# Lookup layer: maxima of the second halves in PSUM, no wait for the candidates on GpSimd, gelus ahead of each tile's seventh sigmoid

## Chip, cores and metric

One core of one Trainium2 chip runs the whole program. The metric is the device time of one execution in microseconds. The kernel before was timed three times: 1588.65, 1589.14 and 1590.52 us, median 1589.14.

## The reference, cut to what matters

Four layers, each an attention and a feed-forward part, over x of 8 x 256 tokens with 128 features, all in float32. The change touches one of them, the feed-forward part of layer 1, a lookup among 1024 reachable experts with product keys:

```python
q = (xn @ w_q.T).reshape(b, s, 2, NH, KD).transpose(2, 0, 1, 3, 4)   # NH = 8 heads, KD = 128
sim = jnp.einsum('pbnhd,hkpd->pbnhk', q, keys_p)                     # 2 halves x 8 heads x 32 keys
scores, idx = jax.lax.top_k(sim, K)                                  # K = 8
all_scores = scores[0][..., :, None] + scores[1][..., None, :]       # 64 sums per head
sc, pk = jax.lax.top_k(all_scores.reshape(b, s, NH, K * K), K)
hmid = jnp.einsum('bnd,bnhkd->bnhk', inputs, down[indices])
hmid = jax.nn.sigmoid(sc) * jax.nn.gelu(hmid, approximate=False)
return jnp.einsum('bnhk,bnhkd->bnd', hmid, up[indices])
```

The other seven parts (four attentions, three feed-forward parts) are the same in both kernels.

## The kernel before, in words

The kernel does not gather. For each of 16 tiles of 128 tokens it works on all 32 x 32 = 1024 experts densely, per head:

- *Similarities.* TensorE (`similar`, L1653) makes 16 x 32 similarities of a tile in bank 6; ScalarE copies them to SBUF (`copy_sims`, L1730). ScalarE also makes the input of that product (`inputs`, L1721). Both run two to three tiles ahead.
- *Sums.* GpSimd adds the first half's 32 similarities of a head to the second half's 32, 1024 sums per token (L1774), into a ring of four, `pairsum`. A sum may start when the mask four heads earlier is done, and the first of a tile also waits for the tile's candidates (L1768).
- *Sigmoids.* ScalarE takes the sigmoid of the 1024 sums (L1748) into PSUM: even heads in banks 0 and 1, odd heads in banks 2 and 3 (`sig_bank`). It waits for the sum and for the mask two heads earlier.
- *Threshold.* VectorE finds the 8 largest of each half of each head (`tops`, L1806: 16 maxima instructions), adds them in four bands to 20 candidates per head (`combine`, L1813: four additions), and takes the 8 largest of these (`bests`, L1823). The eighth is the threshold.
- *Mask.* VectorE keeps the sigmoids whose sum is at or over the threshold (`gated`, L1847).
- *Turn.* TensorE transposes the 8 blocks of 128 masked weights per head and adds up all heads in banks 4 and 5 (L1677).
- *Lower halves, gelus, product, output.* TensorE computes all 1024 expert inputs of a tile in two halves in banks 6 and 7 (`lower`, L1658), ScalarE takes their gelu (`lowered`, L1738), VectorE multiplies them by the summed weights (`mix`, L1832), TensorE multiplies by `up` (`upper`, L1667), VectorE adds the result to x (`add_tile`, L1837).

Each engine works off its own written order, tile by tile, the heads numbered 0 to 7. In the text the seventh sigmoid or mask is that of head 6, the eighth that of head 7. The orders, for tile i:

- ScalarE: sigmoids 0 to 7; behind sigmoid 1 the inputs of tile i+3, behind sigmoid 4 the copy of the similarities of tile i+2, behind sigmoid 6 both gelus of tile i+1 (L1753). Gelu and sigmoid need different tables, so there is a table load ahead of the gelus and one behind them.
- VectorE: masks 0 to 7; behind mask 0 the product of tile i-1 (it needs all eight turns of that tile); behind mask 4 the addition to x of tile i-1, then the maxima and the candidates of tile i+1; behind masks 5 and 6 four each of the maxima of the candidates.
- TensorE: turns 0 to 7; turn 0 waits for the product of tile i-1 (L1675); behind it the similarities of tile i+2 and the output product of tile i-1; behind turn 1 the first lower half of tile i+1 (once the similarities of tile i+2 have been copied out of bank 6), behind turn 2 the second (once tile i-1 is added to x, since bank 7 is shared).
- GpSimd: the eight sums, nothing else.

`steps1` (L1619) writes out the first and the last four tiles and loops over those between, four to a round. No DMA belongs to these steps. `own_wait` (L208) is a one-element memset that VectorE puts between an instruction and a later one of its own that uses the former's result or place.

Of the kernel before, what the change touches and what calls it, by code (L numbers as in the profile page):

```python
# [25 lines left out]
P = 128  # L26
# [63 lines left out]
def build(nc, w, out, layers):  # L90

    with ExitStack() as ctx:
        def sb(name, shape, dt=F32):
            return ctx.enter_context(nc.sbuf_tensor("sb_" + name, shape, dt))
# [16 lines left out]
        vhalf = sb("vhalf", [P, TILES])  # L111
        vbits = sb("vbits", [P, TILES], U32)
        c15 = sb("c15", [P, TILES])
        scratch = sb("scratch", [P, 2])
        rstd = sb("rstd", [P, TILES])
        ntmp = sb("ntmp", [P, TILES])

# [51 lines left out]
        bank = [psum[:, i * GROUP:(i + 1) * GROUP] for i in range(8)]  # L169
# [1170 lines left out]
PK_HEADS, NK, TOPK = 8, 32, 8  # L1340
# [6 lines left out]
def feed_forward(nc, ctx, sb, sem, S, w):  # L1347
# [24 lines left out]
    bn_a, bn_c = sb("bn_a", [P, 1]), sb("bn_c", [P, 1])  # L1372
    xbT = QT[:, 2, :].rearrange("p (a b) -> p a b", a=2)
    sims = OT[:].rearrange("p a b -> p (a b)").rearrange("p (g n) -> p g n", g=4)
    top = sb("top", [P, 2, 16, TOPK])
    combos = QT[:, 4, 0:PK_HEADS * CANDIDATES].rearrange("p (h n) -> p h n", h=PK_HEADS)
    best = sb("best", [P, 2, PK_HEADS, TOPK])
    pairsum = KM[:].rearrange("p a b c -> p (a b c)").rearrange("p (r n) -> p r n", r=4)
# [252 lines left out]
    def weight_bank(c):  # L1631

        return bank[4 + c // 4][:, (c % 4) * P:(c % 4 + 1) * P]

    def sig_bank(h):

        return psum[:, (h % 2) * 2 * GROUP:(h % 2 + 1) * 2 * GROUP]
# [71 lines left out]
    def scalar1(act, A):  # L1709
        weights_in(act, A)  # L1710
        act.wait_ge(ak_done, 1)
        act.activation(AK, bank[4][:], ACT.Copy).then_inc(ak_ready, 1)
        norm_scalar(act, A)
        prepare_scalar(act)
        act.wait_ge(bn_ready, 1)

        def inputs(first, i, t):

            if first > 1:
                act.wait_ge(sim_done, i - 1)  # L1720
            act.activation(xbT[:, t % 2, :], xnT_all[:, bass.ds(i * P, P)], ACT.Identity, bias=bn_c[:], scale=bn_a[:])\  # L1721
               .then_inc(xb_ready, 1)

        def copy_sims(first, i, t):
            act.wait_ge(sim_done, i + 1)
            if first > 3:

                act.wait_ge(top_done, 16 * (i - 3))
                act.wait_ge(gated_ready, PK_HEADS * (i - 3))
            act.activation(sims[:, t % 4, :], bank[6][:], ACT.Copy).then_inc(sims_ready, 1)  # L1730

        def lowered(first, i, t):

            for half_ in range(2):
                act.wait_ge(up_done[1], 2 * i + half_ + 1)
                if half_ == 0 and first > 1:
                    act.wait_ge(back_done[1], i - 1)
                act.activation(HG[:, t % 2, 4 * half_:4 * half_ + 4, :],  # L1738
                               bank[6 + half_][:].rearrange("p (c n) -> p c n", c=4), ACT.Gelu).then_inc(act_ready[1], 1)

        def step(first, last_, i, t):
            for h in range(PK_HEADS):
                n = PK_HEADS * i + h
                act.wait_ge(sum_ready, n + 1)
                if first > 0 or h >= 2:

                    act.wait_ge(gated_ready, n - 1)
                act.activation(sig_bank(h), pairsum[:, h % 4, :], ACT.Sigmoid).then_inc(sig_ready, 1)  # L1748
                if h == 1 and last_ > 2:
                    inputs(first + 3, i + 3, t + 3)  # L1750
                if h == 4 and last_ > 1:
                    copy_sims(first + 2, i + 2, t + 2)
                if h == 6 and last_ > 0:  # L1753
                    lowered(first + 1, i + 1, t + 1)

        inputs(0, 0, 0)
        inputs(1, 1, 1)
        copy_sims(0, 0, 0)
        inputs(2, 2, 2)
        copy_sims(1, 1, 1)  # L1760
        lowered(0, 0, 0)
        steps1(act, step)

    def pool1(pool, A):
        def step(first, last_, i, t):

            pool.wait_ge(sims_ready, i + 1)
            pool.wait_ge(combos_done, len(BANDS) * (i + 1))  # L1768
            s = sims[:, t % 4, :].rearrange("p (h q k) -> p h q k", h=PK_HEADS, q=2)
            for h in range(PK_HEADS):  # L1770
                if first > 0 or h >= 4:
                    pool.wait_ge(gated_ready, PK_HEADS * i + h - 3)
                dst = pairsum[:, h % 4, :].rearrange("p (i j) -> p i j", i=NK)
                pool.tensor_tensor(dst, s[:, h, 0, :].unsqueeze(2).broadcast_to([P, NK, NK]),  # L1774
                                   s[:, h, 1, :].unsqueeze(1).broadcast_to([P, NK, NK]), ALU.add)\
                    .then_inc(sum_ready, 1)

        steps1(pool, step)

    def vector1(dve, A, before_last):  # L1780
# [16 lines left out]
        dve.wait_ge(bn_step, 2)  # L1797
        dve.tensor_tensor(bn_c[:], beta[:], bn_c[:], ALU.subtract).then_inc(bn_ready, 1)

        def tops(i, t, lo, hi):  # L1800

            if lo == 0:
                dve.wait_ge(sims_ready, i + 1)
                S["own_wait"](dve)
            for n in range(lo, hi):
                dve.max(top[:, t % 2, n, :], sims[:, t % 4, n * NK:(n + 1) * NK]).then_inc(top_done, 1)  # L1806

        def combine(i, t):
            dve.wait_ge(top_done, 16 * i + 16)
            pair = top[:, t % 2].rearrange("p (h q) k -> p h q k", q=2)  # L1810
            for lo, hi, n, at in BANDS:
                dst = combos[:, :, at:at + (hi - lo) * n].rearrange("p h (a b) -> p h a b", b=n)
                dve.tensor_tensor(dst, pair[:, :, 0, lo:hi].unsqueeze(3).broadcast_to([P, PK_HEADS, hi - lo, n]),  # L1813
                                  pair[:, :, 1, 0:n].unsqueeze(2).broadcast_to([P, PK_HEADS, hi - lo, n]), ALU.add)\
                   .then_inc(combos_done, 1)

        def bests(i, t, lo, hi):
# [21 lines left out]
        def step(first, last_, i, t):  # L1839
            dve.wait_ge(best_done, PK_HEADS * i + PK_HEADS)  # L1840
            for h in range(PK_HEADS):
                n = PK_HEADS * i + h
                dve.wait_ge(sig_ready, n + 1)
                if first > 0 or h >= 4:
                    dve.wait_ge(wT_done, n - 3)

                dve.scalar_tensor_tensor(out=gated[:, h % 4, :], in0=pairsum[:, h % 4, :],  # L1847
                                         scalar=best[:, t % 2, h, TOPK - 1:TOPK], in1=sig_bank(h),
                                         op0=ALU.is_ge, op1=ALU.mult).then_inc(gated_ready, 1)
                if h == 0 and first > 0:  # L1850
                    mix(i - 1, t - 1)
                if h == 4:
                    if first > 0:
                        add_tile(i - 1)
                    if last_ > 0:
                        tops(i + 1, t + 1, 0, 16)
                        combine(i + 1, t + 1)
                if h == 5 and last_ > 0:
                    bests(i + 1, t + 1, 0, 4)
                if h == 6 and last_ > 0:  # L1860
                    bests(i + 1, t + 1, 4, 8)

        tops(0, 0, 0, 16)
        combine(0, 0)
        bests(0, 0, 0, PK_HEADS)
        steps1(dve, step)
        mix(TILES - 1, TPG - 1)
# [527 lines left out]
```

## Time and profile before

| | before |
|---|---|
| time of the profiled execution | 1589.48 us |
| its span | 1587.7 us |
| TensorE busy | 1408.0 us (89%) |
| VectorE busy | 1001.3 us (63%) |
| ScalarE busy | 910.4 us (57%) |
| GpSimd busy | 706.2 us (44%) |
| mean granted TensorE clock | 0.958 |
| lookup tiles, first sum to last mask | 553.20 to 805.22 us |

Busy times are shares of the whole span; the lookup tiles are about one sixth of it. In the chain of work that ended last, TensorE holds 68%, VectorE 12%, ScalarE 9% and GpSimd 4%. In the slices of the lookup layer GpSimd is busy for nine tenths or more, TensorE for seven to eight.

### The profile page before, as it was taken

How to read it: one execution, taken by the hardware profiler on the slowest of the kernel's cores; microseconds unless marked ns; L12 is line 12 of the kernel's file. 1: busy time of each engine (PE TensorE's matmuls, PEld its weight loads, DVE VectorE, ACT ScalarE, POOL GpSimd, SP SyncE). 2: the span in 40 equal slices, each digit the busy share in tenths (PEclk: the TensorE clock that was granted, in tenths of full speed). 3: DMA queues.
4: the chain of work that ended last, by engine and by line, in shares of the span. 5: the costliest groups of instructions: out<-in, count | busy, mean ns of one | idle time of the engine just before them, and what ended most of it. 6: DMA issues, size and time to landing. Idle time of an engine off the chain costs nothing.

```text
span 1587.7 us, 30115 instructions
## 1 busy us (share of the span) xinstructions
PE 1408.0 (89%) x9483; PEld 945.4 (60%) x9497; DVE 1001.3 (63%) x3372; ACT 910.4 (57%) x1883; POOL 706.2 (44%) x1068
## 2 busy tenths in 40 slices
PE   5998689999999678788878996999899999998998
PEld 2544357777777467677754553544477777775443
DVE  4563456767766589999955553444576676766444
ACT  3665356666666288787846664433376666664321
POOL 4441135554454399999953330000164444542300
PEclk9999799999999789999999998799999999999999
DMA  2007000000000000000000000000000000000000
GB/s 65 18 18 295 1 4 5 4 3 4 6 3 1 27 1 2 1 0 0 1 1 1 1 2 1 27 1 0 4 5 4 3 3 3 3 1 1 1 14 13
DMA packets 12666, 21.78 MB, mean 14 GB/s; under 512 B 3088, under 2 KB 9120, under 8 KB 11936
## 3 DMA queue, kind: packets, MB, share of 16 engines
q1 hardware_dynamic: 12576, 20.63, 3.7%
q8 instruction: 50, 0.82, 0.2%
q14 instruction: 40, 0.33, 0.1%
HBM read 19.58 MB, written 1.05 MB: 13 GB/s over the span
## 4 chain that ended last, share of the span: by engine, by line
PE 68%; DVE 12%; ACT 9%; issue 5%; POOL 4%; DVEq 0%; DMA 0%; ACTq 0%; SPq 0%; POOLq 0%
PE bank L934 7%; PE bank L969 7%; PE bank L947 6%; PE bank L900 4%; PE bank L921 4%; PE bank L1880 3%; PE bank L2119 3%; PE bank L901 3%; POOL sb_KM L1774 3%; PE bank L913 3%; DVE sb_both L1847 3%; PE bank L409 3%; PE bank L451 2%; ACT sb_KM L598 2%; ACT sb_both L598 2%
## 5 line engine op out<-in xcount | busy, mean ns | idle before, releaser
L1213 POOL TENSOR_TENSOR sb_both<-sb_both,sb_winv 128x512 f32<-128x512 f32 x256 | 260.8, 1040 | 293.2 <-DVE sb_winv L1143 293.2
L1036 ACT ACTIVATE sb_both<-sb_both,sb_wneg 128x256 f32<-128x256 f32 x512 | 253.1, 496 | 126.8 <-DVE sb_wneg L1137 126.8
L1774 POOL TENSOR_TENSOR sb_KM<-sb_OT 128x1024 f32<-128x1024 f32 x128 | 240.1, 1912 | 15.8 <-DVE sb_QT L1813 11.1
L1137 DVE CUSTOM_DVE_ANT_0 sb_both<-bank,sb_pen 128x256 f32<-128x256 f32 x512 | 182.1, 420 | 0.0
L1677 PE MATMUL bank<-sb_ident,sb_both 128*128 128x128 f32 x1024 | 137.0, 285 | 47.4 <-DVE sb_both L1847 25.1
L1296 POOL TENSOR_TENSOR sb_ntmp<-sb_rstd 128x2 f32<-128x2 f32 (+2 forms) x123 | 24.2, 196 | 340.2 <-DVE sb_rstd L218 333.8
L1847 DVE SCALAR_TENSOR_TENSOR sb_both<-sb_KM,sb_best,bank 128x1024 f32<-128x1024 f32 x128 | 158.4, 1273 | 17.9 <-ACT bank L1748 17.8
L1748 ACT ACTIVATE bank<-sb_KM 128x1024 f32<-128x1024 f32 x128 | 130.0, 1024 | 44.9 <-DVE sb_both L1847 31.1
L1677 PEld LDWEIGHTS bank<-sb_ident,sb_both 128*128 128x128 f32 x1024 | 118.5, 147 | 59.8 <-DVE sb_both L1847 33.5
L947 PE MATMUL bank<-sb_ident,sb_both 128*128 128x128 f32 x1024 | 134.3, 274 | 8.7 <-DVE sb_QT L1150 5.9
L947 PEld LDWEIGHTS bank<-sb_ident,sb_both 128*128 128x128 f32 x1024 | 118.5, 141 | 27.6 <-issue 13.1
L969 PE MATMUL bank<-sb_QT,sb_VP 128*64 128x256 f32 x1024 | 126.1, 389 | 3.2 <-DVE sb_QT L1150 1.6
L934 PE MATMUL bank<-sb_KM 64*128 64x256 f32 x1024 | 127.8, 389 | 0.0
L1150 DVE COPY sb_QT<-bank 128x512 f32<-128x512 f32 x128 | 87.9, 687 | 41.5 <-PE bank L947 40.0
L934 PEld LDWEIGHTS bank<-sb_KM 64*128 64x128 f32 x1024 | 93.6, 186 | 19.2 <-issue 7.6
L969 PEld LDWEIGHTS bank<-sb_QT,sb_VP 128*64 128x64 f32 x1024 | 69.3, 137 | 51.4 <-issue 21.9
L1036 ACT ACTIVATION_READ_ACCUMULATOR sb_both<-sb_both,sb_wneg 128x1 f32 x512 | 96.0, 187 | 0.0
L1046 ACT ACTIVATE sb_QT<-bank 128x512 f32<-128x512 f32 x128 | 75.2, 587 | 29.3 <-PE bank L947 29.3
L692 DVE TENSOR_REDUCE sb_VP<-bank 128x4 f32<-128x1024 f32 (+1 forms) x48 | 58.7, 1223 | 39.2 <-PE bank L415 39.0
L583 ACT ACTIVATE sb_xnT_all<-bank 128x1024 f32<-128x1024 f32 x48 | 49.0, 1022 | 54.8 <-PE bank L415 54.8
L1027 ACT ACTIVATE sb_KM<-bank 128x512 f32<-128x512 f32 x64 | 38.2, 597 | 59.1 <-PE bank L901 58.9
L1107 DVE COPY sb_KM<-bank 128x512 f32<-128x512 f32 x64 | 44.1, 689 | 40.2 <-PE bank L901 40.2
(282 smaller groups left out, 2748.5 us busy)
## 6 DMA issues: line engine op xcount, KB each, us to landing
sb_ctxT_in<-in_ctxT SPq DMA_DIRECT2D x24, 128.0 KB, 2.3
sb_F<-in_F SPq DMA_DIRECT2D x2, 1024.0 KB
sb_XO<-in_ctx SPq DMA_DIRECT2D x8, 128.0 KB, 2.0
sb_WKQ<-in_WKQ SPq DMA_DIRECT2D x1, 1024.0 KB, 9.0
sb_W1ALL<-in_ctxT SPq DMA_DIRECT2D x1, 1024.0 KB, 4.8
sb_xn_all<-in_keymask SPq DMA_DIRECT2D x1, 1024.0 KB, 4.8
out_x<-sb_x SPq DMA_DIRECT2D x4, 256.0 KB, 2.3
sb_x<-in_x SPq DMA_DIRECT2D x1, 896.0 KB, 5.0
```

Source lines behind the costliest of these rows:

```text
L934: last = pe.matmul(s[:, h, i, :], QK[rows, t, 0, i * P:(i + 1) * P], QK[rows, t, 1, :], start=True, stop=True)
L947: last = pe.transpose(bank[4 + i][:, n * P:(n + 1) * P], PRW[:, t % 4, h, i, kt * P:(kt + 1) * P], ident[:])
L969: last = pe.matmul(bank[6][rows, (t % 2) * SEQ:(t % 2 + 1) * SEQ], VW[:, kt, (2 * t + h) * 64:(2 * t + h + 1) * 64], PTW[:, t % 2, h, kt, ...
L1036: last = act.activation(p, p, ACT.Exp, scale=-1.0, bias=wneg[:, t % 4, h, i:i + 1], accum_out=wsum[:, t % 4, h, i:i + 1])
L1046: act.activation(PTW[:, t % 2, :, :, P:2 * P], bank[5][:].rearrange("p (h i q) -> p h i q", h=2, i=TPB), ACT.Copy).then_inc(w_pt[1], 1)
L1137: dve.tensor_tensor_reduce(PRW[:, t % 4, h, i, :], s[:, h, i, :], mask, -1.0, BIG, ALU.add, ALU.min, wneg[:, t % 4, h, i:i + 1]).then_inc( ...
L1150: dve.tensor_copy(PTW[:, t % 2, :, :, 0:P], bank[4][:].rearrange("p (h i q) -> p h i q", h=2, i=TPB))\
L1213: pool.tensor_tensor(p, p, winv[:, t % 4, :, i:i + 1].broadcast_to([P, 2, SEQ]), ALU.mult).then_inc(w_norm, 1)
L1677: last = pe.matmul(weight_bank(c), gated[:, h % 4, c * P:(c + 1) * P], ident[:], is_transpose=True, start=(h == 0 and c % 4 == 0), stop=(h ...
L1748: act.activation(sig_bank(h), pairsum[:, h % 4, :], ACT.Sigmoid).then_inc(sig_ready, 1)
L1774: pool.tensor_tensor(dst, s[:, h, 0, :].unsqueeze(2).broadcast_to([P, NK, NK]), s[:, h, 1, :].unsqueeze(1).broadcast_to([P, NK, NK]), ALU. ...
L1847: dve.scalar_tensor_tensor(out=gated[:, h % 4, :], in0=pairsum[:, h % 4, :], scalar=best[:, t % 2, h, TOPK - 1:TOPK], in1=sig_bank(h), op0 ...
```

## The change

- Only the first halves' maxima go to `top` in SBUF. The second halves' maxima go to the first 64 columns of a PSUM bank, `second_tops(home)`: bank 2 for tile 0, bank 0 for all others. `tops` therefore does eight maxima to SBUF, then (for bank 0) waits for the fifth mask of the tile before and writes a memset, then does eight maxima to PSUM. The four additions of `combine` take one input from PSUM and one from SBUF.
- GpSimd's wait for the candidates is gone.
- Since bank 0 is also the place of the sigmoids of even heads, the seventh sigmoid of a tile waits until the candidates of the next tile are made. In tile 0 the second sigmoid waits for tile 0's own.
- The two gelus of the next tile, and with them both table loads, stand ahead of the seventh sigmoid in place of behind it.

```diff
--- before.py
+++ after.py
@@ -111,7 +111,7 @@
         vhalf = sb("vhalf", [P, TILES])
         vbits = sb("vbits", [P, TILES], U32)
         c15 = sb("c15", [P, TILES])
-        scratch = sb("scratch", [P, 2])
+        scratch = sb("scratch", [P, 4])
         rstd = sb("rstd", [P, TILES])
         ntmp = sb("ntmp", [P, TILES])
 
@@ -1372,7 +1372,7 @@
     bn_a, bn_c = sb("bn_a", [P, 1]), sb("bn_c", [P, 1])
     xbT = QT[:, 2, :].rearrange("p (a b) -> p a b", a=2)
     sims = OT[:].rearrange("p a b -> p (a b)").rearrange("p (g n) -> p g n", g=4)
-    top = sb("top", [P, 2, 16, TOPK])
+    top = sb("top", [P, 2, PK_HEADS, TOPK])
     combos = QT[:, 4, 0:PK_HEADS * CANDIDATES].rearrange("p (h n) -> p h n", h=PK_HEADS)
     best = sb("best", [P, 2, PK_HEADS, TOPK])
     pairsum = KM[:].rearrange("p a b c -> p (a b c)").rearrange("p (r n) -> p r n", r=4)
@@ -1632,6 +1632,10 @@
 
         return bank[4 + c // 4][:, (c % 4) * P:(c % 4 + 1) * P]
 
+    def second_tops(home):
+
+        return bank[home][:, 0:PK_HEADS * TOPK].rearrange("p (h k) -> p h k", h=PK_HEADS)
+
     def sig_bank(h):
 
         return psum[:, (h % 2) * 2 * GROUP:(h % 2 + 1) * 2 * GROUP]
@@ -1741,17 +1745,21 @@
         def step(first, last_, i, t):
             for h in range(PK_HEADS):
                 n = PK_HEADS * i + h
+                if h == 6 and last_ > 0:
+                    lowered(first + 1, i + 1, t + 1)
                 act.wait_ge(sum_ready, n + 1)
                 if first > 0 or h >= 2:
 
                     act.wait_ge(gated_ready, n - 1)
+                if first == 0 and h == 1:
+                    act.wait_ge(combos_done, len(BANDS))
+                if h == 6 and last_ > 0:
+                    act.wait_ge(combos_done, len(BANDS) * (i + 2))
                 act.activation(sig_bank(h), pairsum[:, h % 4, :], ACT.Sigmoid).then_inc(sig_ready, 1)
                 if h == 1 and last_ > 2:
                     inputs(first + 3, i + 3, t + 3)
                 if h == 4 and last_ > 1:
                     copy_sims(first + 2, i + 2, t + 2)
-                if h == 6 and last_ > 0:
-                    lowered(first + 1, i + 1, t + 1)
 
         inputs(0, 0, 0)
         inputs(1, 1, 1)
@@ -1765,7 +1773,6 @@
         def step(first, last_, i, t):
 
             pool.wait_ge(sims_ready, i + 1)
-            pool.wait_ge(combos_done, len(BANDS) * (i + 1))
             s = sims[:, t % 4, :].rearrange("p (h q k) -> p h q k", h=PK_HEADS, q=2)
             for h in range(PK_HEADS):
                 if first > 0 or h >= 4:
@@ -1797,21 +1804,26 @@
         dve.wait_ge(bn_step, 2)
         dve.tensor_tensor(bn_c[:], beta[:], bn_c[:], ALU.subtract).then_inc(bn_ready, 1)
 
-        def tops(i, t, lo, hi):
-
-            if lo == 0:
-                dve.wait_ge(sims_ready, i + 1)
-                S["own_wait"](dve)
-            for n in range(lo, hi):
-                dve.max(top[:, t % 2, n, :], sims[:, t % 4, n * NK:(n + 1) * NK]).then_inc(top_done, 1)
-
-        def combine(i, t):
+        def tops(i, t, home):
+
+            dve.wait_ge(sims_ready, i + 1)
+            S["own_wait"](dve)
+            for h in range(PK_HEADS):
+                dve.max(top[:, t % 2, h, :], sims[:, t % 4, 2 * h * NK:(2 * h + 1) * NK]).then_inc(top_done, 1)
+            if home == 0:
+                dve.wait_ge(gated_ready, PK_HEADS * (i - 1) + 5)
+                S["own_wait"](dve, 2)
+            for h in range(PK_HEADS):
+                dve.max(second_tops(home)[:, h, :], sims[:, t % 4, (2 * h + 1) * NK:(2 * h + 2) * NK])\
+                   .then_inc(top_done, 1)
+
+        def combine(i, t, home):
             dve.wait_ge(top_done, 16 * i + 16)
-            pair = top[:, t % 2].rearrange("p (h q) k -> p h q k", q=2)
+            second = second_tops(home)
             for lo, hi, n, at in BANDS:
                 dst = combos[:, :, at:at + (hi - lo) * n].rearrange("p h (a b) -> p h a b", b=n)
-                dve.tensor_tensor(dst, pair[:, :, 0, lo:hi].unsqueeze(3).broadcast_to([P, PK_HEADS, hi - lo, n]),
-                                  pair[:, :, 1, 0:n].unsqueeze(2).broadcast_to([P, PK_HEADS, hi - lo, n]), ALU.add)\
+                dve.tensor_tensor(dst, second[:, :, 0:n].unsqueeze(2).broadcast_to([P, PK_HEADS, hi - lo, n]),
+                                  top[:, t % 2, :, lo:hi].unsqueeze(3).broadcast_to([P, PK_HEADS, hi - lo, n]), ALU.add)\
                    .then_inc(combos_done, 1)
 
         def bests(i, t, lo, hi):
@@ -1853,15 +1865,15 @@
                     if first > 0:
                         add_tile(i - 1)
                     if last_ > 0:
-                        tops(i + 1, t + 1, 0, 16)
-                        combine(i + 1, t + 1)
+                        tops(i + 1, t + 1, 0)
+                        combine(i + 1, t + 1, 0)
                 if h == 5 and last_ > 0:
                     bests(i + 1, t + 1, 0, 4)
                 if h == 6 and last_ > 0:
                     bests(i + 1, t + 1, 4, 8)
 
-        tops(0, 0, 0, 16)
-        combine(0, 0)
+        tops(0, 0, 2)
+        combine(0, 0, 2)
         bests(0, 0, 0, PK_HEADS)
         steps1(dve, step)
         mix(TILES - 1, TPG - 1)
```

## Rows read from the trace of the kernel before

**Rows 1.** Groups by line, 450 to 800 us: line, count | busy us, mean ns | idle before
```profile
L1774 POOL TENSOR_TENSOR sb_KM<-sb_OT 128x1024 f32<-128x1024 f32 x127 | 238.2, 1912 | 15.8 <-DVE sb_QT L1813 11.1 <-issue 3.6 <-DVE sb_both L1847 1.1
...
L1847 DVE SCALAR_TENSOR_TENSOR sb_both<-sb_KM,sb_best,bank 128x1024 f32<-128x1024 f32 x125 | 154.6, 1272 | 16.6 <-ACT bank L1748 16.6
```

**Rows 2.** Timeline of a full-clock tile: start, length (us), engine, line, count [idle before]
```profile
726.32 3.66 PE L1677 MATMUL bank<-sb_ident,sb_both 128*128 128x128 f32 x32
...
729.50 2.47 DVE L1847 SCALAR_TENSOR_TENSOR sb_both<-sb_KM,sb_best,bank 128x1024 f32<-128x1024 f32 x2 [0.87 <-ACT bank L1748]
...
730.83 1.09 PE L1677 MATMUL bank<-sb_ident,sb_both 128*128 128x128 f32 x8 [0.85 <-DVE sb_both L1847]
...
732.06 1.29 DVE L1832 TENSOR_TENSOR sb_xn_all<-bank,sb_xn_all 128x512 f32<-128x512 f32 x2
...
733.40 1.09 PE L1677 MATMUL bank<-sb_ident,sb_both 128*128 128x128 f32 x8 [1.48 <-DVE sb_xn_all L1832]
...
738.40 1.48 DVE L1806 MAX8 sb_top<-sb_OT 128x8 f32<-128x32 f32 x15
...
739.62 1.06 PE L1658 MATMUL bank<-sb_xnT_all,sb_downT 128*128 x8
...
739.91 1.23 DVE L1813 TENSOR_TENSOR sb_QT<-sb_top 128x64 f32<-128x64 f32 x4
...
740.51 2.97 PE L1677 MATMUL bank<-sb_ident,sb_both 128*128 128x128 f32 x24
741.26 1.08 ACT L1738 ACTIVATE sb_xn_all<-bank 128x512 f32<-128x512 f32 x2
741.27 15.00 POOL L1774 TENSOR_TENSOR sb_KM<-sb_OT 128x1024 f32<-128x1024 f32 x8 [0.52 <-issue]
...
742.41 1.28 ACT L1748 ACT_TABLE_LOAD   x1
...
743.70 1.97 ACT L1748 ACTIVATE bank<-sb_KM 128x1024 f32<-128x1024 f32 x2
743.78 0.41 DVE L1823 MAX8 sb_best<-sb_QT 128x8 f32<-128x20 f32 x4
...
744.77 2.47 DVE L1847 SCALAR_TENSOR_TENSOR sb_both<-sb_KM,sb_best,bank 128x1024 f32<-128x1024 f32 x2 [0.57 <-ACT bank L1748]
```

**Rows 3.** Timeline of the low-clock tile after it
```profile
743.91 1.09 PE L1677 MATMUL bank<-sb_ident,sb_both 128*128 128x128 f32 x8 [0.43 <-DVE sb_both L1847]
...
746.10 1.09 PE L1677 MATMUL bank<-sb_ident,sb_both 128*128 128x128 f32 x8 [1.09 <-DVE sb_both L1847]
...
747.23 1.29 DVE L1832 TENSOR_TENSOR sb_xn_all<-bank,sb_xn_all 128x512 f32<-128x512 f32 x2
...
748.67 1.94 PE L1677 MATMUL bank<-sb_ident,sb_both 128*128 128x128 f32 x8 [1.47 <-DVE sb_xn_all L1832]
...
756.33 1.06 PE L1658 MATMUL bank<-sb_xnT_all,sb_downT 128*128 128x128 f32 x8
```

**Rows 4.** Busy time by stretch: length; PE, PEld, DVE, ACT, POOL busy; granted clock
```profile
748.30:751.70 3.40, 3.03 (x10) 2.44 (x11) 3.40 (x4) 1.93 (x3) 3.40 (x3) 0.50 0.03 5
...
740.40:755.90 15.50, 12.50 (x90) 10.80 (x89) 14.34 (x42) 12.56 (x15) 14.98 (x9) 0.89 0.01 1
```

**Rows 5.** Additions of L1813 and product of L1832: durations ns min/median/max
```profile
L1813 DVE TENSOR_TENSOR sb_QT<-sb_top x64: 176/179/1262, 552.5 to 787.5; 128x32 f32<-128x32 f32 x48, 128x64 f32<-128x64 f32 x16
...
L1832 DVE TENSOR_TENSOR sb_xn_all<-bank,sb_xn_all x32: 678/686/693, 575.8 to 807.0; 128x512 f32<-128x512 f32 x32
```

**Rows 6.** Timeline of tile 0, tile 14 and the last mask of tile 15
```profile
568.93 1.06 PE L1658 MATMUL bank<-sb_xnT_all,sb_downT 128*128 128x128 f32 x8
...
573.35 2.47 DVE L1847 SCALAR_TENSOR_TENSOR sb_both<-sb_KM,sb_best,bank 128x1024 f32<-128x1024 f32 x2 [0.58 <-ACT bank L1748]
...
791.33 2.47 DVE L1847 SCALAR_TENSOR_TENSOR sb_both<-sb_KM,sb_best,bank 128x1024 f32<-128x1024 f32 x2 [0.58 <-ACT bank L1748]
...
803.94 1.28 DVE L1847 SCALAR_TENSOR_TENSOR sb_both<-sb_KM,sb_best,bank 128x1024 f32<-128x1024 f32 x1 [0.59 <-ACT bank L1748]
```

## The prediction

> **What bounds the kernel now.** I read the busy shares of the profile first (TensorE is the busiest over the whole program), then the groups by line for the lookup layer, which the change alone touches, and then its timeline tile by tile. In the lookup layer TensorE isn't the bound. GpSimd is: the group of sums is busy for 238.2 us and idle only 15.8 us before them, and 11.1 us of that is put down to VectorE's candidate additions of L1813 [rows 1]. The timeline shows what that means: eight sums take 15.00 us, then GpSimd stands for 0.52 us until the next tile's candidates are there, then come eight more [rows 2]. So a tile takes about 15.55 us. The eighth mask of tile 0 starts at 573.35, that of tile 14 at 791.33 (each the first of a merged pair) [rows 6]: 217.98 / 14 = 15.57 us for each of 14 tiles.
>
> The four candidate additions, two SBUF inputs each, take 0.18 us at the median and 1.26 us at most [rows 5]. In the tile shown they start at 739.91 under GpSimd's last sum and end at 741.14, the next sum starts at 741.27 [rows 2]. It looks as if the first one is held until the running sum is over. The multiplication of L1832, with one input in PSUM, lasts 678 to 693 ns in 32 instances, most of them beside a sum [rows 5]: it is not held. So I take it that the change does what it says: additions with one input in PSUM run beside GpSimd, and GpSimd no longer waits for them.
>
> **What the change gives, taken alone.** Without the wait of L1768 GpSimd could do a tile in 15.00 us: 14 gaps of 0.52 to 0.86, which are the 15.8 of [rows 1] less about 6.3 ahead of the first sum and 1.1 in tile 0, or 8.4 us. Starting earlier in tile 0 gives nothing, because ScalarE's gelus stand in front of the first sigmoid there. So 8.4 us is the most.
>
> **What it costs.** The candidates' second halves now lie in bank 0, where sigmoids of even heads write. So the seventh sigmoid waits for the combination, and both gelus, with a table load on each side, are put in front of it. Before, the seventh sigmoid and mask ran while TensorE worked towards the gelus; now they stand behind them. That closes a ring through four engines, and I add it up from the tile of [rows 2] at full clock:
> - The eighth mask starts at 729.50 (first of the pair). TensorE turns it from 730.83 to 731.92; the product of L1832 needs all eight turned and starts at 732.06; TensorE may write the weights' banks again only behind it, at 733.40. From there TensorE has no pause: turn 0, similarities, output product, turn 1, lower half 0, turn 2, lower half 1, the last from 739.62 to 740.68. That is 11.18 us.
> - Second gelu: 0.05 to see it and 0.60 (a pair takes 1.08). The sigmoid's table: 0.07 and 1.28 (in the row, the gelus end at 742.34, the load runs 742.41 to 743.69). Seventh sigmoid: 0.02 and 1.03. To the mask: 0.03. Sum 3.08.
> - Seventh mask and four maxima ahead of the eighth mask: 1.27 and 0.41, less overlap (consecutive ones of both kinds start about 0.07 before the other ends): 1.52.
>
> 11.18 + 3.08 + 1.52 = 15.78 us a tile. GpSimd's 15.00 lies under it: its third sum of a tile now waits for the seventh mask of the tile before. So the ring is longer than the 15.57 of now by 0.21, and 14 tiles pay 2.9 us. In tile 0 the lower half ends at 568.93 + 1.06 = 569.99, so its eighth mask comes at 569.99 + 3.08 + 1.52 = 574.59 in place of 573.35 [rows 6]: 1.2 us. The last tile has no gelu behind it. There GpSimd's third sum starts when the seventh mask of tile 14 ends, 0.25 ahead of the start of its eighth; six sums end 5 x 1.87 + 1.91 = 11.3 later, at 11.0, and with sigmoid and hand-over the last mask starts 12.1 after the eighth of tile 14. Now it is 803.94 - 791.33 = 12.6: 0.5 back. At full clock: 2.9 + 1.2 - 0.5 = **+3.6 us**.
>
> **The clock.** TensorE has slack now, so it costs nothing that its granted clock falls in every second tile: in the tile of [rows 3] it stands at 0.50 for 3.4 us, the low level, 1.2 in place of 2.4 GHz, which makes 0.89 over the tile [rows 4]. The path from the start of the product to that of the last lower half takes 756.33 - 747.23 = 9.10 us there [rows 3], against 739.62 - 732.06 = 7.56 at full clock [rows 2]: 1.54 more; the other low tiles give 1.5 to 1.7. Of the 14 tiles that pay the ring 7 are such, every second one save one. After the change that is on the ring. What did the engine do before the clock fell? Ahead of the low stretch it turned three heads in one go (2.97) and then had pauses of 0.43, 1.09 and 1.47, together 2.99 [rows 2, 3]. Ahead of the tile whose clock stays full it turned four (3.66) and paused 0.85 and 1.48, 2.33 [rows 2]. With the change every tile looks like the former and worse: heads 3 to 5 in one go until 743.48, then a pause until the seventh mask's turn at 740.68 + 3.08 + 1.27 + 0.05 = 745.08, that is 1.60, then 0.44 and 1.48, together 3.52. Bounds per tile: 0 if the clock holds, 1.6 if each tile is hit in full. As the pauses are longer but come earlier, part of a low stretch will fall into them, where it costs nothing. I take the share of now, which stands between: 7 x 1.6 = **+11.2 us**.
>
> The Trainium skill has a rule on this, in "TensorE: Matmul & The Clock Gate", Part 4 on the transpose: transposes do not count as work of TensorE for its clock. Here 32 transposes (726.32, 3.66 us) and eight more are followed by a tile at full clock [rows 2], so the trace is against it. By that rule each tile would be at the low clock in full, the third rival below.
>
> **What costs nothing.** Maxima written to PSUM: no row has one. To SBUF they go at 0.10 each (15 in 1.48); if PSUM doubled the eight, 0.8 us. Additions with a PSUM input: between 4 x 0.18 and, by the longest row of a PSUM input (512 elements, they have 32 or 64), 4 x 0.69 = 2.7 [rows 5]; I take 0.8. The third memset: 0.06. Cover: combination from 739.97 to 740.8, sixth mask and maxima until 742.4; the seventh sigmoid's result is there at 743.73. So 1.3 us of slack; at the upper end of the additions it is used up and the ring is 0.6 longer, 8 us in all. Queued behind the seventh sigmoid are the eighth and the next tile's; these are in the ring already. The wait for the fifth mask in front of the PSUM maxima is met when it comes. The first tile's bank 2 and its wait in front of the second sigmoid (combination over at 553.1, sigmoid at 560.3): nothing.
>
> **Sum.** The profiled execution took 1589.48 us (span 1587.7). 1589.48 + 3.6 + 11.2 = 1604.3; the median of the runs is 0.34 lower, so **1603.9 us**. Range of this case: 1597 to 1611.
>
> **Rivals.**
> 1. The same ring with the clock full throughout: 1589.1 + 3.6 = 1593 us. For it: a low stretch may fall into the new pause of 1.60 us. Against: less pause than that brought the clock down before in about half of the tiles. 12 in 100.
> 2. GpSimd-bound, the other side: GpSimd runs through at 15.00 us, 1589.1 - 8.4 = 1581 us. It would need the ring at 15.0 or less, that is 0.8 us less than I add up, for instance the gelus not in order ahead of the sigmoid, or TensorE's stretch behind the product not needed by the second gelu. The place where it decides is 11.18 + 3.08 + 1.52 against 15.00. I find no term in the rows to give way by so much. 5 in 100.
> 3. Low clock in full in each tile: 3.6 + 14 x 1.6 = 26 us, 1615 us. For it: the same pauses in every tile. Against: the pauses begin well ahead of turn 0, so part of a low stretch covers idle time. 12 in 100.
> 4. Table loads dearer behind a gelu that has just ended: the Trainium skill, "ScalarE: Activation LUTs", What ACT_TABLE_LOAD costs, puts some 1.38 us of drain beside the load's 1.28. In the rows the load starts 0.07 after the gelu and the sigmoid 0.01 after the load, so the drain isn't there. A second delay of the load's own size would give 14 x 1.3 = 18 us more, 1622 us. 1 in 100.
> 5. The additions are held by GpSimd's sum in spite of PSUM (the change doesn't do what it says): up to 1.9 us on VectorE, of which 1.3 is covered, so up to 0.6 x 14 = 8 us more, 1612 us. Against: L1832's narrow spread. 6 in 100.
>
> The forecast has 64 in 100. The range of 8 in 10 leaves out the GpSimd-bound case, part of the full low clock and the dearest ends: 1593 to 1614 us. A measurement of this kernel tells about 0.2%, 3.2 us, from no change. Slower by more than that: forecast, rivals 3, 4, 5 and half of rival 1, 0.89. Same: the other half, 0.06. Faster: 0.05.
>
> **What would show it.** Per tile, 15.8 us or more between the eighth masks; GpSimd's idle time larger than 15.8 us and put down to the mask of L1847, not L1813; ScalarE waiting for TensorE's lower half ahead of the second gelu; the seventh sigmoid right behind the table load, 13.2 us after the eighth mask; a granted clock at 0.50 in parts of half or more of the tiles, and these tiles up to 1.6 us longer; additions well under 1 us beside a running sum. I am wrong if sums stand 15.0 us a tile without gaps, if the seventh sigmoid waits for the combination, or if tiles at low clock are no longer than others.

## The result

The changed kernel takes 1606.87 us (median of 4, 1604.41 to 1607.58) against 1589.09 us before: ratio 1.0108, 95% interval 1.009 to 1.0125. It is slower, as forecast (1603.9 us), and by 3 us more than forecast. Its profiled execution took 1607.58 us, 18.1 more than the one before (1589.48).

| | before | after |
|---|---|---|
| span | 1587.7 | 1605.8 us |
| lookup, first mask to end of last mask | 244.8 | 262.9 us |
| mean tile, eighth mask to eighth mask, 14 tiles | 15.57 | 16.84 us |

The lookup layer's 18.2 us are the whole difference: what lies ahead of its first mask is 1.2 us shorter after, what lies behind its last 1.1 us longer, and those parts differ by such amounts, and more, between the traces of the versions. The groups by line, 450 to 830 us of the changed kernel, answer to [rows 1]:

```profile
L1781 POOL TENSOR_TENSOR sb_KM<-sb_OT 128x1024 f32<-128x1024 f32 x128 | 240.6, 1913 | 33.5 <-DVE sb_both L1859 29.4 <-ACT sb_OT L1734 4.0
L1859 DVE SCALAR_TENSOR_TENSOR sb_both<-sb_KM,sb_best,bank 128x1024 f32<-128x1024 f32 x128 | 158.8, 1275 | 39.7 <-ACT bank L1758 39.7
...
L1742 ACT ACTIVATE sb_xn_all<-bank 128x512 f32<-128x512 f32 x32 | 19.0, 597 | 18.0 <-PE bank L1662 18.0
```

GpSimd's idle time is up from 15.8 to 33.5 us, and none of it is put down to the candidates any more; it waits for masks (L1859). VectorE's masks wait 39.7 us for sigmoids, 16.6 before. The gelus wait 18.0 us for TensorE's lower halves.

The additions of the candidates, by their source line (answer to [rows 5]), run beside GpSimd's sums and are not held:

```profile
L1825 DVE TENSOR_TENSOR sb_QT<-bank,sb_top x64: 180/181/226, 551.2 to 804.4; 128x32 f32<-128x32 f32 x48, 128x64 f32<-128x64 f32 x16
```

At most 0.226 us, where it was 1.262. So the change does what it says: GpSimd no longer waits for the candidates, and the additions are not held. Now the ring of the prediction (product, TensorE, second gelu, table load, seventh sigmoid, masks), first in a tile at full clock (timeline of the changed kernel, answers to [rows 2]; below it a stretch with its granted clock in the third column from the right):

```profile
742.29 1.09 PE L1681 MATMUL bank<-sb_ident,sb_both 128*128 128x128 f32 x8 [1.73 <-DVE sb_both L1859]
...
742.48 2.46 DVE L1859 SCALAR_TENSOR_TENSOR sb_both<-sb_KM,sb_best,bank 128x1024 f32<-128x1024 f32 x2
743.80 1.09 PE L1681 MATMUL bank<-sb_ident,sb_both 128*128 128x128 f32 x8 [0.42 <-DVE sb_both L1859]
...
745.03 1.29 DVE L1844 TENSOR_TENSOR sb_xn_all<-bank,sb_xn_all 128x512 f32<-128x512 f32 x2
...
746.37 1.09 PE L1681 MATMUL bank<-sb_ident,sb_both 128*128 128x128 f32 x8 [1.48 <-DVE sb_xn_all L1844]
...
752.59 1.06 PE L1662 MATMUL bank<-sb_xnT_all,sb_downT 128*128 x8
...
753.68 0.60 ACT L1742 ACTIVATE sb_xn_all<-bank 128x512 f32<-128x512 f32 x1 [0.52 <-PE bank L1662]
754.30 1.28 ACT L1758 ACT_TABLE_LOAD   x1
...
755.59 1.97 ACT L1758 ACTIVATE bank<-sb_KM 128x1024 f32<-128x1024 f32 x2
756.65 1.28 DVE L1859 SCALAR_TENSOR_TENSOR sb_both<-sb_KM,sb_best,bank 128x1024 f32<-128x1024 f32 x1 [1.69 <-ACT bank L1758]
...
757.99 1.09 PE L1681 MATMUL bank<-sb_ident,sb_both 128*128 128x128 f32 x8 [1.73 <-DVE sb_both L1859]
...
737.90:759.70 21.80, 16.02 (x133) 14.37 (x132) 17.50 (x55) 17.65 (x20) 18.78 (x11) 1.00 0.00 0
```

Eighth mask at 742.48, last lower half until 753.65 (11.17), second gelu 0.03 later, table, seventh sigmoid at 755.59 (13.1 after the eighth mask; 13.2 was forecast), seventh mask 756.65, and the next eighth mask at 758.19: 15.71 us; 15.78 was forecast. TensorE's pauses ahead of the seventh turn, of the eighth and of the next tile's first are 1.73, 0.42 and 1.48 (forecast 1.60, 0.44, 1.48), and the granted clock is 1.00 from 737.90 to 759.70, all through the tile.

In other tiles the clock falls (same kernel; the seventh and the eighth turn, the product, the next tile's first turn; then a stretch with its granted clock in the third column from the right; answers to [rows 3, 4]):

```profile
706.67 1.09 PE L1681 MATMUL bank<-sb_ident,sb_both 128*128 128x128 f32 x8 [1.73 <-DVE sb_both L1859]
706.86 2.46 DVE L1859 SCALAR_TENSOR_TENSOR sb_both<-sb_KM,sb_best,bank 128x1024 f32<-128x1024 f32 x2
708.18 1.64 PE L1681 MATMUL bank<-sb_ident,sb_both 128*128 128x128 f32 x8 [0.42 <-DVE sb_both L1859]
709.97 1.29 DVE L1844 TENSOR_TENSOR sb_xn_all<-bank,sb_xn_all 128x512 f32<-128x512 f32 x2 [0.65 <-PE bank L1681]
...
711.31 1.97 PE L1681 MATMUL bank<-sb_ident,sb_both 128*128 128x128 f32 x8 [1.49 <-DVE sb_xn_all L1844]
...
719.50 1.06 PE L1662 MATMUL bank<-sb_xnT_all,sb_downT 128*128 x8
...
708.60:715.40 6.80, 5.32 (x20) 3.88 (x18) 6.16 (x7) 4.27 (x6) 6.62 (x5) 0.50 0.00 0
```

From the eighth mask at 706.86 to the next at 725.10 it is 18.24 us, 2.5 more than at full clock. The low stretch is 6.8 us long here, not 3.4: it holds the eighth turn back (1.64 in place of 1.09), so the product starts 0.56 us late, and it lasts through the next tile's first turn, the similarities and part of the output product. It begins behind pauses of 1.73 and 0.42 us, and the 1.49 lies in it; in the tile at full clock the three pauses are the same. The low stretches of 3.4 us, in four other tiles, begin about with the next tile's first turn, behind all three. Of the 14 tiles after tile 0 five take 15.7 us, one 14.8, four 17.3 to 17.4, and four 18.2.

### The profile page after: what moved, and what is told of

Its sections match the earlier page's. It is cut to its first block, busy times and chain, and to the rows that moved or that the text cites. A ratio compares the mean times of both kernels' runs of the same rounds, so it can differ in the third digit from the quotient of the medians.

```text
span 1605.8 us, 30130 instructions
## 1 busy us (share of the span) xinstructions
PE 1412.9 (88%) x9483; PEld 949.0 (59%) x9497; DVE 992.4 (62%) x3387; ACT 911.3 (57%) x1883; POOL 708.3 (44%) x1068
## 4 chain that ended last, share of the span: by engine, by line
PE 70%; DVE 10%; ACT 9%; POOL 5%; issue 5%; DVEq 0%; DMA 0%; ACTq 0%; SPq 0%; POOLq 0%
PE bank L934 7%; PE bank L969 7%; PE bank L947 6%; POOL sb_KM L1781 4%; PE bank L900 4%; PE bank L921 4%; PE bank L1892 3%; PE bank L2131 3%; PE bank L901 3%; PE bank L913 3%; PE bank L409 3%; PE bank L451 2%; DVE sb_both L1859 2%; PE bank L1681 2%; ACT sb_KM L598 2%
## 5 line engine op out<-in xcount | busy, mean ns | idle before, releaser
L1781 POOL TENSOR_TENSOR sb_KM<-sb_OT 128x1024 f32<-128x1024 f32 x128 | 240.6, 1913 | 33.5 <-DVE sb_both L1859 29.4
L1681 PE MATMUL bank<-sb_ident,sb_both 128*128 128x128 f32 x1024 | 140.7, 289 | 60.1 <-DVE sb_both L1859 37.8
L1859 DVE SCALAR_TENSOR_TENSOR sb_both<-sb_KM,sb_best,bank 128x1024 f32<-128x1024 f32 x128 | 158.8, 1275 | 39.7 <-ACT bank L1758 39.7
L947 PE MATMUL bank<-sb_ident,sb_both 128*128 128x128 f32 x1024 | 134.1, 273 | 8.7 <-DVE sb_QT L1150 5.9
L409 PE MATMUL bank<-sb_QT,sb_outT 32*128 32x512 f32 x384 | 56.8, 662 | 13.7 <-DVE sb_VP L692 5.3
```

Source lines behind the costliest of these rows:

```text
L409: pe.matmul(bank[r][:], q[rows], keys, start=True, stop=False)
L947: last = pe.transpose(bank[4 + i][:, n * P:(n + 1) * P], PRW[:, t % 4, h, i, kt * P:(kt + 1) * P], ident[:])
L1681: last = pe.matmul(weight_bank(c), gated[:, h % 4, c * P:(c + 1) * P], ident[:], is_transpose=True, start=(h == 0 and c % 4 == 0), stop=(h ...
```

## The experiments

Ratios are to the kernel before, from runs on the same chip in turn with it. In the table "mean tile" is the mean distance of eighth masks over 14 tiles in the profiled execution, and "low" how many of these tiles are lengthened by a low clock. The kernel before has low stretches in seven of the 14 tiles, and experiment 8 shows that they don't lengthen the whole.

| kernel | ratio (95%) | mean tile | low |
|---|---|---|---|
| before | 1 | 15.57 | 0 |
| changed | 1.0108 (1.0090 to 1.0125) | 16.84 | 8 |
| 1 gelus back | 1.0245 (1.0200 to 1.0289) | 18.20 | 10 |
| 2 gelus only | 1.0125 (1.0074 to 1.0176) | 16.88 | 8 |
| 3 no wait, SBUF | 1.0131 (1.0086 to 1.0177) | 16.58 | 0 |
| 5 wait kept | 1.0109 (1.0066 to 1.0153) | 16.83 | 8 |
| 6 changed + filler | 1.0006 (0.9993 to 1.0019) | 15.63 | 0 |
| 8 before + filler | 0.9999 (0.9977 to 1.0021) | 15.58 | 0 |
| 4 odd bank | 0.9972 (0.9959 to 0.9986) | 15.27 | 7 |
| 7 odd bank + filler | 0.9940 (0.9917 to 0.9964) | 14.97 | 0 |
| 9 odd bank, wait kept | 1.0075 (1.0048 to 1.0101) | 16.33 | not separable |

### 1. The gelus back behind the seventh sigmoid

```diff
-                if h == 6 and last_ > 0:
-                    lowered(first + 1, i + 1, t + 1)
                 act.wait_ge(sum_ready, n + 1)
...
                 if h == 4 and last_ > 1:
                     copy_sims(first + 2, i + 2, t + 2)
+                if h == 6 and last_ > 0:
+                    lowered(first + 1, i + 1, t + 1)
```

> The changed kernel with one part undone: both gelus stand behind the seventh sigmoid again; maxima in PSUM bank 0, no wait on GpSimd, the seventh sigmoid still waits for the candidates. Theory (the order of the gelus is needed because of bank 0): now a second ring closes, fifth mask, addition, maxima and candidates (3.7 us), seventh sigmoid (1.1), two table loads and gelus (3.8), eighth sigmoid (1.1), then the masks up to the next tile's fifth (7.4): 17.1 us a tile, whatever the clock. 14 x (17.0 - 15.57) = +20, about 1609 us, near the changed kernel; the path through TensorE, 14.3 us or 15.9 at low clock, lies under it, so tiles at low clock are not longer. Rival (the moved gelus alone are the loss, bank 0 costs nothing): 1581 to 1589 us.

It is slower than the changed kernel, at 1.0245 where about 1.013 was expected (1609 us). The best tiles take 17.33 us, near the 17.1 that I added up, so the second ring is there (timeline of this kernel in one of these tiles: addition to x, candidates, seventh sigmoid, table, eighth sigmoid, eighth mask):

```profile
710.47 0.29 DVE L1849 TENSOR_TENSOR sb_x<-bank,sb_x 128x128 f32 x1 [0.44 <-PE bank L1671]
...
712.33 0.52 DVE L1825 TENSOR_TENSOR sb_QT<-bank,sb_top 128x64 f32<-128x64 f32 x4
...
712.88 1.03 ACT L1756 ACTIVATE bank<-sb_KM 128x1024 f32<-128x1024 f32 x1 [2.64 <-DVE sb_QT L1825]
...
713.93 1.28 ACT L1742 ACT_TABLE_LOAD   x1
...
717.62 1.97 ACT L1756 ACTIVATE bank<-sb_KM 128x1024 f32<-128x1024 f32 x2
718.68 2.47 DVE L1859 SCALAR_TENSOR_TENSOR sb_both<-sb_KM,sb_best,bank 128x1024 f32<-128x1024 f32 x2 [2.79 <-ACT bank L1756]
```

ScalarE stands for 2.64 us until the candidates are there, and only then come tables and gelus. What I had wrong is "whatever the clock": nine tiles take 18.4 to 19.0 and the last of the 14 17.6. The first row shows why. Ahead of the maxima VectorE adds tile i-1 to x and waits for TensorE's output product, and TensorE is on this ring too. That wait is 0.44 to 0.46 us in the four tiles of 17.3, which have a low stretch of 3.4 us, and 0.6 to 2.1 in the others, which have one of 6.8. No tile of this kernel is free of a low stretch, so what its ring takes at full clock isn't seen. Once the maxima share the even heads' bank, moving the gelus is the lesser evil: it saves 1.4 us a tile.

### 2. The kernel before with the gelus moved, nothing else

```diff
+                if h == 6 and last_ > 0:
+                    lowered(first + 1, i + 1, t + 1)
                 act.wait_ge(sum_ready, n + 1)
...
-                if h == 6 and last_ > 0:
-                    lowered(first + 1, i + 1, t + 1)
```

> The kernel before with one part of the change alone: the two gelus of the next tile ahead of the seventh sigmoid. Maxima in SBUF, GpSimd's wait kept. Theory (the ring product, turn 0, similarities, output, lower halves, second gelu, table, seventh sigmoid, masks 7 and 8 is the loss, and the low clock lies on it): 15.7 us in full-clock tiles, 17.3 to 18.2 in low-clock ones, +16 to +19 us, 1605 to 1608 us, as the changed kernel. Rival (the PSUM maxima or contention from GpSimd running ahead cost the time): within 3 us of the kernel before.

The move alone costs what the change costs: mean tile 16.88, full-clock tiles 15.67 to 15.71, low ones 17.3 and 18.2. It has eight such low tiles, as many as the changed kernel. PSUM and the missing wait have no share in the loss that these numbers show.

### 3. The kernel before without GpSimd's wait

```diff
             pool.wait_ge(sims_ready, i + 1)
-            pool.wait_ge(combos_done, len(BANDS) * (i + 1))
```

> The kernel before without GpSimd's wait for the candidates (L1768), maxima in SBUF, all else as before. If the additions with two SBUF inputs are held only until the running sum ends and then go ahead of the next: GpSimd's gap shrinks or stays, 1581 to 1589 us. If they are held as long as GpSimd has sums to do, or alternate with them so that each addition waits for one sum (four times up to 1.9 us a tile): VectorE loses up to 7 us a tile and the kernel is slower by 20 us and more. The second is what the form of the change (PSUM in place of the wait) assumes; I give it 60 in 100.

Slower, by a constant: every tile takes 16.5 to 16.7 us. The low clock stands in six of the 14 and lengthens none by more than 0.13. Source line and timeline of this kernel:

```profile
L1812 DVE TENSOR_TENSOR sb_QT<-sb_top x64: 177/180/1945, 551.5 to 802.5; 128x32 f32<-128x32 f32 x48, 128x64 f32<-128x64 f32 x16
...
701.05 1.92 POOL L1773 TENSOR_TENSOR sb_KM<-sb_OT 128x1024 f32<-128x1024 f32 x1
...
704.62 15.02 POOL L1773 TENSOR_TENSOR sb_KM<-sb_OT 128x1024 f32<-128x1024 f32 x8 [1.66 <-DVE sb_both L1846]
...
717.39 2.49 DVE L1812 TENSOR_TENSOR sb_QT<-sb_top 128x64 f32<-128x64 f32 x4
...
719.81 1.27 DVE L1846 SCALAR_TENSOR_TENSOR sb_both<-sb_KM,sb_best,bank 128x1024 f32<-128x1024 f32 x1
```

GpSimd now starts each tile's first sum at once (701.05 here), and the row from 704.62 holds the second to the eighth sum and, last, the first of the next tile. So the eighth ends at 717.76 and the next tile's first at 719.63. Of the four additions, which start at 717.39, the first takes 0.447 us, until the eighth sum is over, the second 1.917, until the next tile's first is over, and the other two 0.179 each. In 10 of the 15 tiles that follow tile 0 an addition is held like this over a whole sum; in the other five the next tile's first sum is already running when the additions start, and only one of them is held, until its end. (The 1.945 is from tile 0, where three are held one behind the other.) Queued behind the additions is the sixth mask (719.81), and GpSimd's second sum has to wait for it, 1.52 us in those ten tiles and 1.66 in the five: 15.02 + 1.52 = 16.54, 15.02 + 1.66 = 16.68, the two lengths of a tile here. So neither of the two cases that I had written down came: at most one addition a tile is held over a whole sum, not four, and the price is paid on GpSimd. The wait in the kernel before prevents this: the next tile's sum doesn't come in between. The Trainium skill, "SBUF — State Buffer", Who interferes with whom, says that a VectorE instruction with two SBUF inputs contends with a GpSimd instruction that reads SBUF, and that one with at most one SBUF input doesn't (outside certain fast modes). These runs agree: up to 1.917 us in the tiles behind tile 0 here, 0.226 at most in the changed kernel. They add that GpSimd's next sum can come ahead of VectorE's next addition.

### 5. The changed kernel with GpSimd's wait kept

```diff
             pool.wait_ge(sims_ready, i + 1)
+            pool.wait_ge(combos_done, len(BANDS) * (i + 1))
```

> The changed kernel with GpSimd's wait for the candidates kept. Theory (GpSimd is not on the ring any more; it waits for the seventh mask anyway): within 2 us of the changed kernel, 1605 to 1609 us. Rival (GpSimd running ahead slows VectorE): several us faster than the changed kernel.

As expected: ratio 1.0109, mean tile 16.83. (The median, 1602.0 us, lies below the range that was written down in microseconds, but so does the kernel before on that chip, 1586.0; the ratio is what compares.) GpSimd isn't on the ring of the changed kernel, so what the change frees there is worth nothing.

### 6. Constant matmuls in TensorE's pauses

```diff
                 last.then_inc(wT_done, 1)
+                if h == 5 and last_ > 0:
+                    pe.wait_ge(act_ready[1], 2 * i + 3)
+                    for _ in range(FILL):
+                        pe.matmul(bank[6][:, 0:P], ident[:], ident[:], start=True, stop=True)
+                if h == 7 and last_ > 0:
+                    pe.wait_ge(act_ready[1], 2 * i + 4)
+                    for _ in range(FILL):
+                        pe.matmul(bank[7][:, D:2 * D], ident[:], ident[:], start=True, stop=True)
```

> The changed kernel with five matmuls of constants (128x128, about 1.1 us) added on TensorE behind the sixth turn and five behind the eighth of each tile but the last, into places of banks 6 and 7 that nobody reads; they lie in TensorE's pauses of 1.7 and 1.5 us. Theory (some 17 us of the loss are low-clock stretches on the ring): the granted clock stays at 1.00 in nearly all tiles, tiles take 15.7 us, and the kernel is 14 to 17 us faster than the changed one, 1590 to 1593 us. Rival (the clock is a symptom, the length of the ring at full clock is the loss): the extra work costs or changes nothing, 1605 us or more.

`FILL` is 5. This separates clock and ring. Timeline and a stretch of 14 tiles of this kernel:

```profile
727.34 1.28 PE L1689 MATMUL bank<-sb_ident 128*128 128x128 f32 x10
729.23 1.09 PE L1682 MATMUL bank<-sb_ident,sb_both 128*128 128x128 f32 x8 [0.61 <-DVE sb_both L1868]
730.75 1.09 PE L1682 MATMUL bank<-sb_ident,sb_both 128*128 128x128 f32 x8 [0.42 <-DVE sb_both L1868]
731.67 1.28 PE L1693 MATMUL bank<-sb_ident 128*128 128x128 f32 x10
733.32 1.09 PE L1682 MATMUL bank<-sb_ident,sb_both 128*128 128x128 f32 x8 [0.36 <-DVE sb_xn_all L1853]
...
572.40:791.30 218.90, 199.63 (x1652) 184.74 (x1652) 194.48 (x591) 175.50 (x194) 210.02 (x113) 1.00 0.00 1
```

The pauses shrink to 0.61, 0.42 and 0.36, the granted clock is 1.00 over all 14 tiles, and each tile takes 15.66 to 15.74 us, the last 14.83. The ratio is 1.0006. So the ring at full clock costs next to nothing against before, and the low clock is the loss: 16.84 - 15.63 = 1.21 us a tile, 16.9 us in all.

### 8. The same filler in the kernel before

```diff
+                if h == 6 and last_ > 0:
+                    pe.wait_ge(act_ready[1], 2 * i + 3)
+                    for _ in range(3):
+                        pe.matmul(bank[6][:, 0:P], ident[:], ident[:], start=True, stop=True)
...
+                    for _ in range(5):
```

> Control: the kernel before with three constant matmuls behind the seventh turn and five behind the eighth. Theory (GpSimd bounds the kernel before, its low-clock stretches of TensorE cost nothing): no low stretch in the lookup tiles, or fewer, and the same time within 0.2%. Rival (the filler also speeds up what is not on the ring, so that the filler's gain in the changed kernel says nothing of the ring): faster by 4 us or more.

The clock is full over all 14 tiles here too (seven of them had a low stretch before), and the time is the same, 0.9999. So a low clock of TensorE cost nothing in the kernel before, and the filler's gain in the changed kernel is a gain on the ring.

### 4. The odd heads' bank

```diff
-                if h == 6 and last_ > 0:
+                if h == 7 and last_ > 0:
                     act.wait_ge(combos_done, len(BANDS) * (i + 2))
...
-                        tops(i + 1, t + 1, 0)
-                        combine(i + 1, t + 1, 0)
-                if h == 5 and last_ > 0:
-                    bests(i + 1, t + 1, 0, 4)
-                if h == 6 and last_ > 0:
-                    bests(i + 1, t + 1, 4, 8)
+                        first_tops(i + 1, t + 1)
+                if h == 5 and last_ > 0:
+                    tops(i + 1, t + 1, 2, True)
+                    combine(i + 1, t + 1, 2)
+                if h == 6 and last_ > 0:
+                    bests(i + 1, t + 1, 0, PK_HEADS)
```

The gelus stand behind the seventh sigmoid, as in experiment 1; `first_tops` makes the first halves' maxima, `tops` the second halves'.

> Another version: second halves' maxima in bank 2, where odd heads' sigmoids lie, made behind the sixth mask, so that the eighth sigmoid waits for the candidates and not the seventh; the gelus stand behind the seventh sigmoid as in the kernel before, and the two table loads with the gelus (3.8 us) cover VectorE's work on the candidates. No wait on GpSimd. Theory: the path through TensorE and the gelus ends in the eighth mask then, 14.3 us at full clock and 15.9 at low, GpSimd's 15.0 us bound full-clock tiles: 1589.1 - 8.4 plus up to 4 for low-clock tiles, 1581 to 1586 us, its sums without gaps in most tiles. Rival (the low clock comes in long stretches and takes it all back): 1587 us or more.

Faster than both kernels: 1585.2 us, at the upper side of the 1581 to 1586 expected. The conflict over the bank is now hidden by the gelus (timeline):

```profile
719.44 1.09 ACT L1742 ACTIVATE sb_xn_all<-bank 128x512 f32<-128x512 f32 x2
720.00 0.52 DVE L1827 TENSOR_TENSOR sb_QT<-bank,sb_top 128x64 f32<-128x64 f32 x4
...
721.84 1.98 ACT L1756 ACTIVATE bank<-sb_KM 128x1024 f32<-128x1024 f32 x2
722.90 2.47 DVE L1861 SCALAR_TENSOR_TENSOR sb_both<-sb_KM,sb_best,bank 128x1024 f32<-128x1024 f32 x2 [0.53 <-ACT bank L1756]
```

The candidates are ready at 720.52, the eighth sigmoid could not start before 721.84 for the table's sake. Tiles take 14.7 to 14.9 and 15.5 to 15.9 us in turn, the longer ones with the low clock.

### 7. The odd bank with filler

The edit of experiment 6, with four matmuls behind the seventh turn and five behind the eighth.

> The odd-bank version with constant matmuls in TensorE's pauses, four behind the seventh turn (0.9 us) and five behind the eighth (1.1 us). If the low clock is all that keeps that version above GpSimd's 15.00 us a tile (it took 15.27 on the mean, 15.86 and 14.74 in turn): no low stretch, tiles of 15.0 us, 14 x 0.27 = 4 us less than the odd-bank version, ratio to the kernel before about 0.994 to 0.995. Rival (VectorE, busy for 14.2 us of each tile, bounds it): no gain.

0.9940. The stretch of 14 tiles: GpSimd (fifth pair) is busy in all of it, and every tile takes 14.95 to 14.98 us. It is the fastest version here.

```profile
573.40:783.00 209.60, 194.22 (x1630) 182.41 (x1629) 195.34 (x589) 174.05 (x194) 209.60 (x113) 1.00 0.00 1
```

### 9. The odd bank with GpSimd's wait kept

The edit of experiment 5, made in the version of experiment 4.

> The odd-bank version with GpSimd's wait for the candidates kept. Theory (what PSUM gives is that the additions are no longer held, so the candidates are ready some us ahead of GpSimd's next tile, and the wait itself costs nothing): the same time as without it, ratio to the kernel before about 0.997. Rival (taking the wait away is the gain): back to the time of the kernel before.

The expectation failed. The wait costs 1.1 us a tile here, and the rival was not far enough either: 1.0075 is slower than before. Timeline:

```profile
711.12 0.52 DVE L1828 TENSOR_TENSOR sb_QT<-bank,sb_top 128x64 f32<-128x64 f32 x4
...
711.80 15.02 POOL L1782 TENSOR_TENSOR sb_KM<-sb_OT 128x1024 f32<-128x1024 f32 x8 [2.89 <-DVE sb_QT L1828]
```

In this order the candidates come behind the sixth mask, and in this tile GpSimd had finished its eight sums 2.89 us before its next could start. That is the longest of its pauses ahead of a tile; they are 0.48 to 2.89 us, 1.27 at the mean, and 15.02 + 1.27 = 16.3 is the mean tile. I had read the candidates' lead from experiment 4's kernel, whose GpSimd runs without the wait; its own pace is part of that lead. So the wait has to go, so that GpSimd can run on under the additions. That PSUM is needed with it is shown only in the order of the kernel before (experiment 3): the odd-bank order with the maxima in SBUF was not run.

## Why the prediction was right

By its own steps, the profiled executions against each other, from the first mask of each:

| step | forecast | measured |
|---|---|---|
| tile 0, later eighth mask | +1.2 | +0.7 |
| ring at full clock, 14 tiles | +2.9 | +1.0 |
| low clock on the ring | +11.2 | +16.8 |
| last tile | -0.5 | -0.3 |
| sum | +14.8 | +18.2 |

- *The additions with one PSUM input are not held, and the wait is gone:* right, 0.226 us at most.
- *A ring over product, TensorE, second gelu, table, seventh sigmoid and masks takes the bound from GpSimd:* right; 15.67 to 15.75 against 15.78. Experiments 2 and 5 show that it is this and not PSUM or GpSimd. The term for 14 tiles was too large by 1.9, half of it because the ring is 0.08 shorter than added up, in 13 tiles, and half because the last of the 14 has no similarities ahead of its output product and takes 14.84; I had given all 14 the full ring.
- *The low clock comes to lie on the ring:* right, and experiments 6 and 8 show it from both sides. The term is mis-sized. I took 7 tiles at 1.6 us. It was 8 tiles at 2.1: four at 1.65 and four at 2.5, since low stretches came in twos (6.8 us), which I had seen nowhere in the steady tiles of before, and began in the eighth turn ahead of the product, on a part of the ring that I had not given a price at low clock. The bound of 1.6 per tile was therefore no bound. Part of a low stretch does fall into the pauses, as I wrote (6.8 us cost 2.5, less than twice the 1.65 of a 3.4), but the sum had no such term: it took over the count of before, 7, and that the count came to 8 is in part luck, since nothing in the rows gave it.
- *The size of the sum:* closer than its terms. The clock term was 5.6 us too small, the ring and tile 0 together 2.4 too large; these errors cancel in part.
- *Costs nothing:* the maxima to PSUM (mean 0.185 us against 0.178 to SBUF), the additions (0.52 for the four), the memset. Right: the seventh sigmoid starts right behind the table load, not behind the candidates.
- *Rivals:* the full clock throughout (1593) is what filler makes of the kernel, not what the chip does by itself. The full low clock in every tile (1615) did not come: eight tiles were hit, not 14, but those hit paid 2.1 at the mean and not 1.6. GpSimd as the bound at 15.00 is seen in experiment 7, but only where the maxima lie in the odd bank and the filler is added. Dearer table loads and held additions did not come: in the rows the load starts 0.02 us behind the gelu and the sigmoid 0.01 behind the load, and no addition takes more than 0.226.
- *Transposes:* the Trainium skill, "TensorE: Matmul & The Clock Gate", Part 4, has them not count as work for the clock. [rows 2] are against it, and the changed kernel too: from 737.94 to 747.30 TensorE does nothing but turns, and the granted clock is 1.00 there and for the rest of that tile.

## What to carry to other kernels

When a wait is taken off the bounding engine, write down the ring that bounds next, through every engine in its written order, before looking at the gain; here it took 15.7 us, 0.7 more than the 15.0 of the engine that was freed. A resource conflict costs least where a forced pause already stands: putting the maxima in the bank of the sigmoid behind the table loads, not of the one ahead, with the gelus back in their old place, turned +1.1% into -0.3%. And TensorE's slack hides its low clock; once it is on the ring, its pauses must be counted, and filling them can be worth more than the edit itself.

## What was not expected of the hardware

- The granted clock fell to its low level around pauses of 1.73, 0.42 and 1.48 us with two bursts of 1.09 between them: behind all three for 3.4 us, or behind the first two for 6.8 us. With these pauses filled down to 0.61, 0.42 and 0.36 by 1.28 us of constant matmuls at two places it did not fall once in 14 tiles. The pauses alone don't say in which tile it falls: they are the same, within 0.02 us, in the six tiles that kept the full clock and in the eight that lost it.
- An addition with two SBUF inputs under a running GpSimd sum lasted up to 1.945 us, where the median is 0.18, and the one behind it could be held by the next sum. With one input in PSUM the most was 0.226.
- That low stretches come in twos in the changed kernel (four times) and singly in the kernel before is measured; why is not settled here. Longer pauses are one difference between the two, and no run varies them one by one.
